# A window-attention and linear-attention block on one core: the last image pair's q moved to another tile, two of its steps moved from GpSimd to VectorE, new instruction orders

## The chip, the core and the metric

The kernel runs on one core of a Trainium2 chip, in one launch, all in float32. Its engines are TensorE (PE: matmuls from SBUF into PSUM), VectorE (DVE), ScalarE (ACT), GpSimd (POOL, which works in SBUF alone) and SyncE (SP), whose queue issues the transfers. Each engine runs its own list of instructions in program order, and semaphores make one wait for another. The metric is the device time in microseconds of one execution. The kernel before takes 760.77 us, the median of three runs.

## What is computed

The input is eight images of 48 channels and 48x48 pixels. Two layers follow one another:

```python
# layer 0: 8x8 windows, 4 heads, then a gated 3x3 convolution
qkv = xw @ qkv_w.T + qkv_b
attn = softmax(q @ k.T / sqrt(12) + bias)
x = x + proj(attn @ v)
a, b = split(conv1x1(x, w1)); g = edge_pad(a * sigmoid(b))
x = x + leaky(conv3x3(g, w2) + b2)
# layer 1: linear attention over all 2304 pixels, 6 heads
x = x + dwconv(x, cpe1); y = ln2d(x)
act_res = silu(conv1x1(y, act_proj)); y = conv1x1(y, in_proj)
t = silu(dwconv(y, dwc)); q, k = elu(t @ qk) + 1; v = t
z = 1 / (q . mean(k) + 1e-6)
attn = (rope(q) @ (rope(k).T @ v)) * z + dwconv(v, lepe)   # lepe: positional convolution
x = x + conv1x1(attn * act_res, out_proj)
x = x + dwconv(x, cpe2)
x = x + fc2(gelu(fc1(ln2d(x))))
```

## The kernel before

Two images make a pair, one in partitions 0 to 47 and one in 64 to 111, so there are four pairs, numbered 0 to 3. Layer 0 walks a pair in six strips of 8 rows, layer 1 in three chunks of 16 rows (768 pixels). A piece of work on one engine for one strip or chunk is a job, written name.pair.number: `at.3.1` is the attention product of pair 3, chunk 1. Five strings, `PE_ORDER`, `ACT_ORDER`, `DVE_ORDER`, `POOL_ORDER` and `SP_ORDER`, list each engine's jobs, and nothing else sets the order. In `PE_ORDER`, `@k` names one of four PSUM slots, and `+n` puts n matmuls of 128x128 in front of the job whose results nobody reads (L853); they fill a stretch in which TensorE would wait.

The jobs of layer 1 that matter here, with their lines in the kernel before:

- `c11` to `c18` (DVE, L1203) add eight taps of the depthwise convolution into `QS`; `ts` (ACT) writes t into `TP`. `kt`, `vt`, `q` (PE) make k, v and q from `TP`.
- `ke` and `ko` (ACT L1020, DVE L1220) turn k's PSUM into `KX`; `kr` (POOL, L1316 and L1323, six instructions) rotates it; `kv` (PE L781) forms the products with v, `ks` (DVE L1236) sums them over chunks, and after the last chunk `kp` and `kk` give the weights `kv_sb`, `km_sb` and `kv2_sb`.
- `qe` and `qo` (ACT L1027, DVE L1226) turn q's PSUM into `Q`. `Q` is part of the tile `QH`, which also holds the hidden layer of the feed-forward part: `qe` of a pair waits for the last `f2` of the pair before, and `ge` (Gelu, L1046) waits for all three `am` of its own pair.
- `qc` and `qs` (POOL, L1334 and L1336, two instructions each) multiply a chunk of q by the cosine table into `LV` and by the sine table into `QS`.
- `dn` (PE L813) and `z` (ACT L1038, L1040) give 1/denominator; `z` overwrites q, so it waits for `qc` and `qs`. `at` (PE L826) needs `qc`, `qs` and `kk`; `az` (DVE L1254) multiplies.
- `c20` (ACT L1010) and `c21` to `c28` (DVE L1213) form the positional convolution of a chunk in `CT`, which has two buffers. The third chunk of a pair thus waits until `op` has read the first one. `am` (DVE L1258) adds attention to it, `ym` (POOL L1368) multiplies by `AR`, and `op` (PE L596) with `oz` (DVE L1262) projects and adds to the image in `XB`.
- `pz` (SP L505) places the image back into the padded tile `XP`; `d3` (PE L606, 36 matmuls, 72 records in the trace) convolves it and needs its own chunk and the next one placed. `x4`, `xc2`, `sq2`, `va2`, `rs2`, `yn2` normalise, `f1x`, `ge`, `f2`, `o` are the feed-forward part, and `st` stores.

Each matmul in float32 leaves two records. ScalarE reloads its function table (L1051) when it goes between Gelu and exponential or logarithm.

## Time and profile before

| | us |
|---|---|
| runs before: median (lowest to highest) | 760.77 (759.55 to 765.72) |
| the profiled execution, timed | 761.57 |
| its span in the trace | 759.7 |
| TensorE / VectorE / ScalarE / GpSimd busy | 723.6 / 506.2 / 465.0 / 298.7 |

The profile's timeline gives a start, a duration, the engine, the line, what is written from what, and a count; `[9.99 <-PE ps L826]` says that the engine stood idle for 9.99 us just before and what ended it. Neighbouring rows of one line are merged, and the start of an instruction may overlap the end of the one before by some 0.08 us. TensorE's busy time holds the filler matmuls of L853 too (63.1 us over the span).

### The profile page before, as it was taken

The numbers are of one execution on the slowest core, as the hardware profiler recorded it, in microseconds if no ns is written. First come the engines' busy times: TensorE is split into PE (matmuls) and PEld (weight loads), VectorE is DVE, ScalarE is ACT, GpSimd is POOL, SyncE is SP. The second block draws the span as 40 slices with busy tenths as digits, with TensorE's granted clock in tenths as the row PEclk, the third lists the DMA queues.
The fourth block names the chain that finished last, engine by engine and source line by source line (L and its number), as shares of the span: only waits on it lengthen the run. The fifth ranks groups of instructions, "written<-read, shape, count | busy, mean of one in ns | idle before, by whom it ended". The sixth has DMA issues, their size and how long they took to land.

```text
span 759.7 us, 19754 instructions
## 1 busy us (share of the span) xinstructions
PE 723.6 (95%) x8464; PEld 462.0 (61%) x8464; DVE 506.2 (67%) x646; ACT 465.0 (61%) x657; POOL 298.7 (39%) x230
## 2 busy tenths in 40 slices
...
GB/s 46 48 75 2 17 17 17 1 2 2 32 17 2 33 16 64 17 18 2 33 16 56 54 19 17 2 3 1 17 17 16 33 17 2 16 33 21 29 17 32
...
## 3 DMA queue, kind: packets, MB, share of 16 engines
...
q10 hardware_dynamic: 512, 0.04, 0.0%
HBM read 4.87 MB, written 3.54 MB: 11 GB/s over the span
## 4 chain that ended last, share of the span: by engine, by line
PE 63%; DVE 22%; POOL 7%; ACT 4%; issue 4%; DMA 0%; SPq 0%; DVEq 0%; ACTq 0%; POOLq 0%
PE ps L606 19%; PE ps L596 7%; DVE QS L1203 7%; PE ps L853 7%; DVE CT L1213 6%; PE ps L697 6%; PE ps L672 4%; PE ps L683 3%; PE ps L843 3%; PE ps L781 2%; PE ps L651 2%; PE ps L660 2%; POOL KX L1323 1%; PE ps L724 1%; POOL KX L1316 1%
## 5 line engine op out<-in xcount | busy, mean ns | idle before, releaser
L1349 POOL TENSOR_TENSOR SC<-SC,mx 128x768 f32<-128x768 f32 x48 | 75.5, 1575 | 191.3 <-DVE mx L1156 191.3
L606 PE MATMUL ps<-XP,wdw 48*64 48x384 f32 x1728 | 144.5, 483 | 1.2 <-POOL XP L1354 0.6
L1213 DVE SCALAR_TENSOR_TENSOR CT<-TP,vec_sb,CT 112x768 f32<-112x768 f32 x96 | 127.8, 1353 | 1.1
L606 PEld LDWEIGHTS ps<-XP,wdw 48*64 48x64 f32 x1728 | 70.1, 132 | 68.5 <-issue 54.8
L1203 DVE SCALAR_TENSOR_TENSOR QS<-XP,vec_sb,QS 112x768 f32<-112x768 f32 x96 | 100.6, 1092 | 1.1 <-ACT QS L1004 0.7
L1152 DVE TENSOR_TENSOR SC<-ps,bias_sb 128x768 f32<-128x768 f32 x48 | 45.8, 954 | 60.4 <-PE ps L672 60.1
L606 PE MATMUL ps<-G,w_sb 48*64 48x384 f32 x864 | 72.5, 484 | 0.0
L697 PEld LDWEIGHTS ps<-vx,PT 128*128 128x128 f32 x576 | 66.3, 192 | 7.8 <-issue 5.0
L697 PE MATMUL ps<-vx,PT 128*128 128x52 f32 x576 | 68.4, 274 | 0.3 <-ACT PT L938 0.3
L853 PEld LDWEIGHTS ps<-ident_sb 128*128 128x128 f32 x484 | 58.5, 199 | 12.8 <-issue 11.6
L853 PE MATMUL ps<-ident_sb 128*128 128x128 f32 x484 | 63.1, 287 | 0.0
L1051 ACT ACT_TABLE_LOAD x48 | 61.6, 1283 | 0.9
L918 ACT ACTIVATE kx<-ps,hmask_sb 112x384 f32<-112x384 f32 x96 | 47.7, 581 | 18.5 <-DVE qw L1143 18.5
L934 ACT ACTIVATE SC<-SC 128x768 f32<-128x768 f32 x48 | 40.4, 846 | 24.3 <-POOL SC L1349 24.1
L606 PEld LDWEIGHTS ps<-G,w_sb 48*64 48x64 f32 x864 | 34.5, 132 | 32.6 <-issue 29.0
L1354 POOL TENSOR_TENSOR XP<-XP,YB 112x768 f32<-112x768 f32 x12 | 22.4, 1866 | 72.7 <-DMA YB<-YF 72.7
L1316 POOL TENSOR_TENSOR KX<-KX,rope_th_sb 98x384 f32<-98x384 f32 x12 | 15.7, 1308 | 89.5 <-DVE KX L1220 89.5
L672 PE MATMUL ps<-kx,qw 48*64 48x256 f32 (+1 forms) x768 | 44.0, 355 | 7.0 <-ACT kx L918 6.6
L1156 DVE TENSOR_REDUCE mx<-SC 128x12 f32<-128x768 f32 x48 | 45.8, 953 | 1.7
L1194 DVE TENSOR_TENSOR LV<-LV,XB 112x768 f32<-112x768 f32 x24 | 25.0, 1041 | 32.1 <-ACT LV L987 32.0
L938 ACT ACTIVATE PT<-ps 128x768 f32<-128x768 f32 x48 | 38.5, 809 | 12.3 <-PE ps L683 12.0
L1368 POOL TENSOR_TENSOR CT<-CT,AR 112x768 f32<-112x768 f32 x12 | 23.2, 1937 | 55.2 <-DVE CT L1258 55.2
...
## 6 DMA issues: line engine op xcount, KB each, us to landing
...
wln_sb<-in_const_dram SPq DMA_DIRECT2D x6, 9.0 KB
```

What stands on the lines that cost most here:

```text
L596: mm = pe.matmul(slot(job)[half(c, HALF), r * BANK:r * BANK + SPX], w[half(r)], src[half(r), c * SPX:(c + 1) * SPX], start=True, stop=True)
L606: mm = pe.matmul(slot(job)[half(c, HALF), r * BANK:r * BANK + SPX], w[half(r), tap * HALF:(tap + 1) * HALF], shifted(t, d * CROWS + c * WI ...
L672: mm = pe.matmul(slot(job)[half(r, HALF), c * BANK + at:c * BANK + at + heads * TOK], qw[n % 2][half(c), w * TOK:(w + 1) * TOK], kx[half(c ...
L697: mm = pe.matmul(o[:, :, hp * 2 * VCOL:(hp + 1) * 2 * VCOL], PT[t // 3][:, k * 128:(k + 1) * 128], va[:, hp, :, w, :], start=True, stop=True)
L853: pe.matmul(slot(job)[:, 0:128], ident_sb[:, :], ident_sb[:, :], start=True, stop=True)
L918: op_ = act.activation(dst[:, h], src, ACT.Identity, scale=head_mask[h])
L1051: act.preload_act_table_set(TABLE[name, i, n])
L1152: dve.tensor_tensor(sc, two(job, 128).rearrange("p b (j m) -> p b j m", m=TOK), bias_sb[:, :].unsqueeze(1).unsqueeze(1).broadcast_to([128, ...
L1156: dve.tensor_reduce(mx[:, (u % NSC) * 12:(u % NSC) * 12 + 12], SC[u % NSC].rearrange("p (j m) -> p j m", m=TOK), AX.X, ALU.max)\
L1203: dve.scalar_tensor_tensor(out=rows16(T0[n]), in0=win, scalar=v(f"dwc_{TAPS[k]}"), in1=rows16(T0[n]), op0=ALU.mult, op1=ALU.add).then_inc( ...
L1213: dve.scalar_tensor_tensor(out=ct, in0=win, scalar=v(f"lepe_{TAPS[k]}"), in1=ct, op0=ALU.mult, op1=ALU.add).then_inc(lepe_step, 1)
L1349: pool.tensor_tensor(sc, sc, bc_last(mx[:, (u % NSC) * 12:(u % NSC) * 12 + 12], TOK), ALU.subtract).then_inc(sub_ready, 1)
```

## The change

Four edits stand beside the new orders.

```diff
+        def q_of(i):
+            return Gp[:, :, :].rearrange("p y x -> p (y x)") if i == PAIRS - 1 else Q
+        def ct(i, n):
+            if (i, n) == (PAIRS - 1, CH - 1):
+                return XP[PAIRS % 2][0:RG].rearrange("p y x -> p (y x)")[:, 0:CPX]
+            return CT[(i * CH + n) % 2]
+        def ct_free(eng, i, n):
+            if (i, n) == (PAIRS - 1, CH - 1):
+                wait_filled(eng, ("d3", i - 1, n))
+            elif i * CH + n >= 2:
+                wait_filled(eng, ("op", (i * CH + n - 2) // CH, (i * CH + n - 2) % CH))
...
                 elif name == "qe":
-                    if i:
+                    if i == PAIRS - 1:
+                        wait_filled(act, ("cv", i, CH - 1))
+                    elif i:
                         wait_filled(act, ("f2", i - 1, CH - 1))
...
                 elif name[:2] == "ge":
-                    act.wait_ge(am_ready, (i + 1) * CH)
+                    if i == PAIRS - 1:
+                        wait_filled(act, ("f2", i - 1, CH - 1))
+                    else:
+                        act.wait_ge(am_ready, (i + 1) * CH)
...
# on VectorE, for pair 3 alone
+                elif name == "ym":
+                    dve.wait_ge(am_ready, kc + 1)
+                    wait_read(dve, ("ac", i, n))
+                    dve.tensor_tensor(ct(i, n), ct(i, n), chunk(AR, n), ALU.mult).then_inc(ym_last, 1)
+                elif name == "qc":
+                    wait_read(dve, ("q", i, n))
+                    wait_filled(dve, ("ac", i, n))
+                    dst = chunk(LV[i % 2], n)
+                    ty, tx = rope_of(n, 0)
+                    dve.tensor_tensor(eight(dst), eight(chunk(q_of(i), n)), ty, ALU.mult).then_inc(qc_half, 1)
+                    dve.wait_ge(qc_half, n + 1)
+                    dve.tensor_tensor(rows16(dst), rows16(dst), tx, ALU.mult).then_inc(qc_last, 1)
...
# one line of an order table, before and after
-    f2.3.2@2+6
+    f2.3.2@3+6
```

Pair 3's q lives in `G` (the gate's padded image, free after that pair's last `cv`), so it no longer shares `QH` with pair 2's feed-forward part. The positional convolution of its last chunk lives in the even pairs' padded image, free after `d3.2.2`, and `c20.3.2` waits for that. `qc.3` and `ym.3` are VectorE's now: nine instructions of 112x768 with both inputs in SBUF. All other work is the same. The order tables are written anew from the first pair on. The filler matmuls go from 242 to 205.

Three places of the new orders follow. First TensorE early in pair 0, around `s2.0.0` (L626 to L630; L655 to L659 after). Before, from `s2.0.0` to the scores `sc0.0.4` (the second L672 group):

```order
L626 MATMUL ps<-vec_sb,wsq_sb 112x1
L627 MATMUL ps<-vec_sb,wsq_sb 112x1
L630 MATMUL ps<-vec_sb,wfc_sb 64x1 x6
L683 MATMUL ps<-ident_sb,SC 128x128 x6
L672 MATMUL ps<-kx,qw 64x128 x4
L672 MATMUL ps<-kx,qw 64x256 x4
L651 MATMUL ps<-XP,wqk_sb 64x192 x8
L697 MATMUL ps<-vx,PT 128x2x26 x12
L660 MATMUL ps<-wv_sb,XW 64x48 x12
L683 MATMUL ps<-ident_sb,SC 128x128 x6
L672 MATMUL ps<-kx,qw 64x256 x4
```

and after (L753 and L754 are the gate's two matmuls `w1`, L744 is `pj`, L701 the scores):

```order
L659 MATMUL ps<-vec_sb,wfc_sb 64x1 x6
L753 MATMUL ps<-XP,wsq_sb 112x384
L754 MATMUL ps<-XP,wsq_sb 112x384
L712 MATMUL ps<-ident_sb,SC 128x128 x6
L744 MATMUL ps<-OT,wproj_sb 64x3x8x8 x4
...
L726 MATMUL ps<-vx,PT 128x2x26 x12
L689 MATMUL ps<-wv_sb,XW 64x48 x12
L753 MATMUL ps<-XP,wsq_sb 112x384
L754 MATMUL ps<-XP,wsq_sb 112x384
L701 MATMUL ps<-kx,qw 64x256 x4
```

Two gate jobs and one projection now stand ahead of `sc0.0.4`, and one transpose (L683) has gone behind it. On VectorE `x1.0.1` and `g.0.0` have moved up behind `s2.0.0`, ahead of `qb.0.4`.

Second, GpSimd in pair 2, from the second k rotation `kr.2.1` on. Before (L1316 and L1323 rotate k, L1334 and L1336 are `qc` into `LV` and `qs` into `QS`, L1354 is `x2.3`):

```order
L1323 TENSOR_TENSOR KX<-KX,rope_tw_sb 98x16x12 x2
L1334 TENSOR_TENSOR LV<-QH,rope_y_sb 112x768
L1336 TENSOR_TENSOR LV<-LV,rope_x_sb 112x768
L1334 TENSOR_TENSOR QS<-QH,rope_y_sb 112x768
L1336 TENSOR_TENSOR QS<-QS,rope_x_sb 112x768
L1354 TENSOR_TENSOR XP<-XP,YB 112x16x48
L1334 TENSOR_TENSOR QS<-QH,rope_y_sb 112x768
L1336 TENSOR_TENSOR QS<-QS,rope_x_sb 112x768
L1334 TENSOR_TENSOR LV<-QH,rope_y_sb 112x768
L1336 TENSOR_TENSOR LV<-LV,rope_x_sb 112x768
L1354 TENSOR_TENSOR XP<-XP,YB 112x16x48
```

and after, from the same first `x2.3` (L1404) on, where L1384 and L1386 are `qc` and `qs`:

```order
L1404 TENSOR_TENSOR XP<-XP,YB 112x16x48
L1384 TENSOR_TENSOR LV<-QH,rope_y_sb 112x768
L1386 TENSOR_TENSOR LV<-LV,rope_x_sb 112x768
L1384 TENSOR_TENSOR LV<-QH,rope_y_sb 112x768
L1386 TENSOR_TENSOR LV<-LV,rope_x_sb 112x768
L1384 TENSOR_TENSOR QS<-QH,rope_y_sb 112x768
L1386 TENSOR_TENSOR QS<-QS,rope_x_sb 112x768
L1404 TENSOR_TENSOR XP<-XP,YB 112x16x48
```

The last `x2.3` stood behind two rotations of q since the one before it; now it stands behind three, and one fewer follows it. On VectorE two convolution steps (`c16.2.2` and `c17.2.2`) that stood ahead of `ko.2.0`, whose result starts this chain, now stand behind it.

Third, VectorE at the end, from the weights `kp.3.0` (L1243, L1245; L1285, L1287 after) to the second projection `oz.3.1`. Before:

```order
L1243 SCALAR_TENSOR_TENSOR kv_sb<-ps,wln_sb 112x2x48
L1245 TENSOR_TENSOR km_sb<-ps,wln_sb 112x2x48
L1249 COPY kv_sb<-ps 112x128
L1254 TENSOR_TENSOR QH<-ps,QH 112x768
L1258 TENSOR_TENSOR CT<-CT,QH 112x768
L1254 TENSOR_TENSOR QH<-ps,QH 112x768
L1258 TENSOR_TENSOR CT<-CT,QH 112x768
L1254 TENSOR_TENSOR QH<-ps,QH 112x768
L1262 SCALAR_TENSOR_TENSOR XB<-ps,vec_sb,XB 112x768
L1213 SCALAR_TENSOR_TENSOR CT<-TP,vec_sb,CT 112x768
L1262 SCALAR_TENSOR_TENSOR XB<-ps,vec_sb,XB 112x768
L1213 SCALAR_TENSOR_TENSOR CT<-TP,vec_sb,CT 112x768 x7
```

and after, the stretch around `kp.3.0` (L1310 and L1312 are `qc.3`, L1255 the convolution steps, L1296 `az`, L1300 `am`, L1304 `ym`):

```order
L1278 TENSOR_TENSOR kv_sum<-ps,kv_sum 113x144
L1310 TENSOR_TENSOR LV<-G,rope_y_sb 112x768
L1312 TENSOR_TENSOR LV<-LV,rope_x_sb 112x768
L1310 TENSOR_TENSOR LV<-G,rope_y_sb 112x768
L1312 TENSOR_TENSOR LV<-LV,rope_x_sb 112x768
L1285 SCALAR_TENSOR_TENSOR kv_sb<-ps,wln_sb 112x2x48
L1287 TENSOR_TENSOR km_sb<-ps,wln_sb 112x2x48
L1255 SCALAR_TENSOR_TENSOR CT<-TP,vec_sb,CT 112x768
L1255 SCALAR_TENSOR_TENSOR XP<-TP,vec_sb,XP 112x768
L1291 COPY kv_sb<-ps 112x128
L1255 SCALAR_TENSOR_TENSOR XP<-TP,vec_sb,XP 112x768 x2
L1296 TENSOR_TENSOR G<-ps,G 112x768
```

Four instructions of `qc.3` stand between the last sum and `kp.3.0`. The eight steps of the last chunk's convolution stood mostly behind `oz.3.1`; now all eight stand ahead of it, between `az`, `am`, `ym` and `oz`. From `az.3.0` (the last row above) to `oz.3.1` there are twelve more instructions, and behind it only `am.3.2`, `ym.3.2` and `oz.3.2`. On TensorE `op.3.2` and `d3.3.1` no longer stand behind the feed-forward part of chunk 0: `d3.3.0`, `d3.3.1`, `xc2.3.0` and `d3.3.2` follow one another, and the three chunks' normalisations and feed-forward parts come after them.

## Rows read from the trace of the kernel before

**Rows 1.** The page's part 4, the chain that ended last, by engine.
```profile
PE 63%; DVE 22%; POOL 7%; ACT 4%; issue 4%; DMA 0%; SPq 0%; DVEq 0%; ACTq 0%; POOLq 0%
```

**Rows 2.** Windows: stretch, then length and each engine's busy us, clock, DMA.
```profile
54.00:60.50 6.50, 6.50 (x64) 4.23 (x67) 5.16 (x9) 4.62 (x10) 2.63 (x2) 0.50 0.00 0
...
400.00:490.00 90.00, 89.88 (x1123) 52.59 (x1116) 33.35 (x49) 57.64 (x83) 18.28 (x12) 1.00 0.13 31
...
538.40:592.00 53.60, 50.96 (x593) 27.20 (x593) 45.61 (x43) 25.24 (x33) 53.10 (x35) 1.00 0.04 12
...
676.00:706.40 30.40, 29.95 (x294) 23.64 (x292) 16.66 (x19) 6.27 (x7) 20.02 (x12) 1.00 0.12 21
706.40:736.00 29.60, 29.60 (x340) 16.45 (x344) 4.87 (x5) 9.04 (x10) 1.82 (x1) 1.00 0.10 21
736.00:759.70 23.70, 19.40 (x198) 12.46 (x188) 3.95 (x4) 12.62 (x14) 0.00 (x0) 1.00 0.10 26
```

**Rows 3.** Timeline, pair 0 around `sc0.0.4` and a gate job: TensorE, then ScalarE.
```profile
52.63 0.88 PE L672 MATMUL ps<-kx,qw 48*64 48x256 f32 x16 [2.40 <-ACT kx L918]
53.95 1.56 PE L672 MATMUL ps<-kx,qw 48*64 48x128 f32 x16
...
65.25 0.81 PE L724 MATMUL ps<-XP,wsq_sb 113*112 113x384 f32 x2
65.90 0.81 PE L725 MATMUL ps<-XP,wsq_sb 113*112 113x384 f32 x2
...
50.50 1.99 ACT L918 ACTIVATE kx<-ps,hmask_sb 112x384 f32<-112x384 f32 x4 [4.53 <-DVE qw L1143]
```

**Rows 4.** Timeline, start of pair 2's chain of rotations: VectorE, then GpSimd.
```profile
527.75 9.74 DVE L1203 SCALAR_TENSOR_TENSOR QS<-XP,vec_sb,QS 112x768 f32<-112x768 f32 x10
538.43 1.01 POOL L1316 TENSOR_TENSOR KX<-KX,rope_th_sb 98x384 f32<-98x384 f32 x1 [14.76 <-DVE KX L1220]
```

**Rows 5.** Timeline, VectorE while GpSimd rotates q of pair 2.
```profile
565.01 11.48 DVE L1213 SCALAR_TENSOR_TENSOR CT<-TP,vec_sb,CT 112x768 f32<-112x768 f32 x5
```

**Rows 6.** Timeline, GpSimd in pair 3.
```profile
665.58 1.01 POOL L1316 TENSOR_TENSOR KX<-KX,rope_th_sb 98x384 f32<-98x384 f32 x1
...
670.25 2.05 POOL L1323 TENSOR_TENSOR KX<-KX,rope_tw_sb 98x192 f32<-98x192 f32 x2
...
673.80 1.81 POOL L1336 TENSOR_TENSOR LV<-LV,rope_x_sb 112x768 f32<-112x768 f32 x1
...
690.42 2.41 POOL L1336 TENSOR_TENSOR QS<-QS,rope_x_sb 112x768 f32<-112x768 f32 x1
```

**Rows 7.** Timeline, VectorE in pair 3.
```profile
661.65 0.94 DVE L1220 SCALAR_TENSOR_TENSOR KX<-KX,ps 98x768 f32<-98x768 f32 x1
675.88 0.31 DVE L1236 TENSOR_TENSOR kv_sum<-ps,kv_sum 113x144 f32<-113x144 f32 x1 [2.03 <-issue]
688.79 0.96 DVE L1254 TENSOR_TENSOR QH<-ps,QH 112x768 f32<-112x768 f32 x1 [9.99 <-PE ps L826]
699.06 1.01 DVE L1262 SCALAR_TENSOR_TENSOR XB<-ps,vec_sb,XB 112x768 f32<-112x768 f32 x1
699.99 7.33 DVE L1213 SCALAR_TENSOR_TENSOR CT<-TP,vec_sb,CT 112x768 f32<-112x768 f32 x7
```

**Rows 8.** Timeline, ScalarE in pair 3.
```profile
743.09 0.84 ACT L987 ACTIVATE LV<-LV 112x768 f32<-112x768 f32 x1
...
745.24 2.48 ACT L1046 ACTIVATE QH<-ps,fc1b 128x768 f32<-128x768 f32 x3
```

**Rows 9.** Timeline, TensorE in pair 3: `d3.3.0`, `d3.3.2`, last `f1x`, last `f2`.
```profile
706.39 6.04 PE L606 MATMUL ps<-XP,wdw 48*64 48x384 f32 x72 [0.45 <-issue]
730.05 5.98 PE L606 MATMUL ps<-XP,wdw 48*64 48x384 f32 x72
749.65 2.12 PE L596 MATMUL ps<-LV,wfc_sb 48*64 48x384 f32 x24
753.23 2.17 PE L843 MATMUL ps<-QH,wfc_sb 64*64 64x384 f32 x24
```

More of the change, by code:

```diff
@@ new lines @@
+    kv.0.2@2 xc.1.0@1 kp.0.0@0 xc.1.1@3 va.1.0@2 dn.0.0@1 dn.0.1@0 dn.0.2@3 kk.0.0@2 ip.1.0@2 at.0.0@1 at.0.1@0
+    at.0.2@2 va.1.1@1 xc.1.2@3 op.0.0@0 ac.1.0@1 va.1.2@2 op.0.1@3 ip.1.1@0 ac.1.1@1 ip.1.2@3+19 d3.0.0@0
+    xc2.0.0@2+5 op.0.2@1 ac.1.2@3 va2.0.0@0 f12.0.0@2+21 f10.0.0@1 f11.0.0@3 d3.0.1@0 f2.0.0@2 xc2.0.1@1
+    d3.0.2@3 vt.1.0@0 vt.1.1@1 xc2.0.2@2 va2.0.1@3 qk.2.0@0 va2.0.2@1 kt.1.0@2 kt.1.1@3 f12.0.1@1 f10.0.1@2
+    f11.0.1@3 sc0.2.0@0 sc1.2.0@2 qk.2.1@3 f2.0.1@1 f12.0.2@0 f10.0.2@2 sc0.2.1@3 f11.0.2@0 kv.1.0@2 f2.0.2@1
@@ new lines @@
+    w1.2.2@2 op.1.1@3 q.1.2@1 av.2.4@0 cv.2.0@3 dn.1.2@2 d3.1.0@1 at.1.2@0 xc2.1.0@3 ot.2.4@2 tr0.2.5@1
+    tr1.2.5@0 va2.1.0@3 pj.2.4@2 w1.2.3@1 op.1.2@0 av.2.5@2 f12.1.0@3 f11.1.0@0 f10.1.0@1 w1.2.4@3 ot.2.5@2
+    f2.1.0@0 d3.1.1@1 pj.2.5@2 d3.1.2@3 xc2.1.1@0 w1.2.5@1 xc2.1.2@2 va2.1.1@3 cv.2.1@0 f11.1.1@1 va2.1.2@2
+    f12.1.1@3 f10.1.1@0 qk.3.0@1 cv.2.2@0 sc1.3.0@2 sc0.3.0@1 f2.1.1@3 f10.1.2@0 f12.1.2@1 f11.1.2@3 qk.3.1@0
+    d0.2.0@1 sc0.3.1@2 f2.1.2@3 xc.2.0@0 tr0.3.0@1 sc1.3.1@2 va.2.0@3 qk.3.2@0 v.3.0@1 tr1.3.0@2 d0.2.1@3
@@ L143 @@
+    c20.3.0 c20.3.1 sq2.2.2 c20.3.2 ge0.2.1 ge1.2.1 rs2.2.2 ke.3.1 ve.3.1 ge2.2.1 ve.3.2 ke.3.2 ge2.2.2 ge1.2.2
+    ge0.2.2 qe.3.0 qe.3.1 qe.3.2 z.3.0 z.3.1 z.3.2 x4.3.0 x4.3.1 sq2.3.0 x4.3.2 sq2.3.1 rs2.3.0 rs2.3.1 sq2.3.2
+    ge2.3.0 ge0.3.0 ge1.3.0 rs2.3.2 ge2.3.1 ge0.3.1 ge1.3.1 ge2.3.2 ge1.3.2 ge0.3.2
 """
@@ L178 @@
-    o.3.1 o.3.2
+    c24.3.1 yn2.2.2 ko.3.1 c25.3.0 ks.3.0 c25.3.1 c26.3.0 c26.3.1 c27.3.0 c27.3.1 ko.3.2 o.2.1 c28.3.0 qo.3.0
+    o.2.2 qc.3.0 ks.3.1 qo.3.1 qo.3.2 ks.3.2 qc.3.1 qc.3.2 kp.3.0 c28.3.1 c21.3.2 kk.3.0 c22.3.2 c23.3.2 az.3.0
+    c24.3.2 am.3.0 c25.3.2 ym.3.0 c26.3.2 az.3.1 c27.3.2 am.3.1 az.3.2 ym.3.1 oz.3.0 c28.3.2 oz.3.1 am.3.2
+    ym.3.2 oz.3.2 yn2.3.0 yn2.3.1 o.3.0 yn2.3.2 o.3.1 o.3.2
 """
```

260 lines of the change are left out of this document (127 added, 133 removed).

## The prediction

> **What bounds the kernel now.** I read the page first, then a table of windows, then the timeline engine by engine. TensorE stands at 95% busy and carries 63% of the chain that ended last, VectorE 22%, GpSimd 7% [rows 1]. That average hides two regimes. Up to about 538 us TensorE has real work in nearly every stretch, so a gap on it is lost for good. From 538 on, chains set the pace: between 538.4 and 592 GpSimd is busy 53.10 of 53.60 us [rows 2], from a first k rotation that had waited 14.76 us for VectorE's `ko.2.0` on [rows 4]. Pair 3 ends the program, with nothing behind it. There the reader is to see what TensorE's 29.95 busy of 30.40 us between 676.0 and 706.4 conceals [rows 2]: it is largely fillers. GpSimd turns q six times in a row, from the end of the last k rotation at 670.25 + 2.05 = 672.3 to 690.42 + 2.41 = 692.83 [rows 6]; VectorE waits 9.99 us for the product behind it [rows 7]. Then the convolution of the last chunk takes VectorE from 699.99 to 707.32 [rows 7].
>
> I cut the end into four stretches of the profiled execution. A: up to the end of `oz.3.1`, 699.06 + 1.01 = 700.07 [rows 7]. B: from there to `d3.3.0` at 706.39, 6.3 us of placing DMAs [rows 9]. C: to the end of `d3.3.2`, 730.05 + 5.98 = 736.03, 29.6 us [rows 9]. D: to the end of the span 759.7, 23.7 us [rows 2].
>
> **The tail, stretch by stretch.**
>
> *Stretch A.* On VectorE `ko.3.2` (661.65 before) now stands behind all steps of two convolutions but one, three steps more than it did [rows 7]. A step beside GpSimd's work costs between 9.74 / 10 = 0.97 us and 11.48 / 5 = 2.3 us [rows 4, 5]; beside the short k rotations I take 1.5, so 4.5 us later. GpSimd took the result only at 665.58 though, 3.0 us after `ko.3.2` had ended at 662.59; so the last k rotation, which ended at 672.3 [rows 6, 7], ends 4.5 - 3.0 us later by this, and with 0.4 for the slower steps of the rotation 1.9, at 674.2. The last sum ended at 675.88 + 0.31 = 676.2 [rows 7]; now it ends at 674.2 + 2.2 for `kv.3.2` + 0.4 = 676.8.
>
> Behind it come four instructions of `qc`, while GpSimd runs `qs.3.1` and `qs.3.2`. A 112x768 operation of VectorE that meets nobody takes 0.96 us [rows 7]: 3.8 us in all. The nearest row of the same kind, two inputs in SBUF beside q rotations, is the five steps in 11.48 us: 2.3 us each, 9.2 us in all, and there GpSimd's second instruction takes 2.41 us, against 1.81 alone [rows 5, 6]. The two take turns. I take the contended price, since q rotations are what run beside it: 676.8 + 9.2 = 686.0. `kp.3.0` 0.5 gives 686.5, `dn` x3, `kk` and its copy (estimate) 3.4 give 689.9, `at.3.0` 1.5 plus latency gives 692.0, `az.3.0` 692.95. Twelve instructions follow, at 9.74 / 10 = 0.97 us each [rows 4], and GpSimd is through by then: 704.6, with a little waiting 705.1. So A ends 5.0 us later than before, though q's path is shorter, because eight convolution steps that stood behind it stand inside it now.
>
> The Trainium skill speaks against this move. "SBUF — State Buffer", section "Who interferes with whom", says that a VectorE instruction with two SBUF inputs contends with a GpSimd instruction that reads SBUF, and that one blocks the other for the whole instruction. By that rule the price is the contended one, as taken here; without it the sum of the tail would be the 6.4 us given below as the other bound. By that rule, the trace's 2.3 us agrees.
>
> *Stretch B.* The same eight placing DMAs after `oz.3.0` and `oz.3.1`; `oz.3.0` ends 2 us ahead of `oz.3.1` instead of 1, so 5.9 instead of 6.3 us, and `d3.3.0` starts at 711.0.
>
> *Stretch C.* Before, `op.3.2`, a normalisation, fillers and the feed-forward part of chunk 0 stood between the three convolutions. Now `am`, `ym`, `op` and `oz` of chunk 2 take about 4 us after `oz.3.1`, and their DMAs, 4 to 5 us more, land while `d3.3.0` runs. So C is three times 5.85, one `xc2` of 0.65 and 0.1: 18.3 us instead of 29.6 [rows 9]. It ends at 729.3. That is 11.3 us saved.
>
> *Stretch D.* What C no longer does comes here. ScalarE sets it: `x4.3.2`, two squares, two `rs2` of 1.75 (two passes, 0.9 and 0.84), three Gelu 2.48, then table load, the third `rs2`, table load and Gelu, with one more load before the first Gelu; a load takes the 1.3 us between 743.93 and 745.24 [rows 8]: 0.1 + 0.9 + 0.7 + 3.5 + 0.8 + 1.3 + 2.5 + 1.3 + 1.8 + 1.3 + 2.5 = 16.7. Two thirds of `f2.3.1` follow (1.4). From the last `f1x` to the end of the last `f2` it is 753.23 + 2.17 - 749.65 = 5.75 us, and from there to the end of the span 4.3 us, as before [rows 9, 2]. Sum 28.1, against 23.7: 4.4 us lost.
>
> Tail: +5.0 - 0.4 - 11.3 + 4.4 = **-2.3 us**. If `qc` met nobody, `kp.3.0` would come about 5 us earlier; then `at` and the copy of `kk` wait for each other and 4.1 us of it arrive at `oz.3.1`: **-6.4 us**. These are the tail's two bounds.
>
> `ym` on VectorE (three times 0.96) is in the twelve; GpSimd's share of it (1.8 each) leaves the path. q in `G` costs nothing by itself: TensorE is through with the gate's convolutions of pair 3 long before the first q rotation at 672.3. It would pay only if `q.3` came before `f2.2.2`, and `qe.3` still stands behind all nine Gelu of pair 2 on ScalarE. The third chunk in `XP` is what lets the convolution into A. The fillers (37 fewer) cost nothing where a wait covers them; where it does not, one is about 0.23 us.
>
> **The start.** TensorE waits 2.40 us before `sc0.0.4`, for ScalarE, which had waited 4.53 us for VectorE behind `s2.0.0` [rows 3]. Now 2.6 us more of TensorE's work (two gate jobs of 65.90 + 0.81 - 65.25 = 1.46 [rows 3], a projection of 0.45, less a transpose of 0.75, these two estimates) stands ahead, and `qb.0.4` comes 1.3 us later behind `x1.0.1` and `g.0.0`. So 1.3 us is gained and a gap of some 1.1 us stays. Right behind the old gap the granted clock falls to 0.50, the 1.2 GHz level, for 6.5 us in which TensorE is busy throughout [rows 2]; the 16 records of a score group take 1.56 us instead of 0.88 [rows 3]. That costs half of 6.5, 3.3 us. Whether a gap of 1.1 us brings the fall the rows do not tell; I take half. Start: **-3.0 us**, bounds -1.3 and -4.6, and nothing if another gap takes its place.
>
> **Pair 2.** Two convolution steps leave the front of `ko.2.0`: -2.1 us on the chain that GpSimd fills from 538. GpSimd's own sum stays. The last `x2.3` comes behind one more q rotation (4.6 us beside VectorE, twice rows 5's 2.3), `d0.3.1` with it; against that, fewer rotations follow. Of this I count +1.1 at `xc.3.1`. Pair 2: **-1.0 us**, bounds -2.1 and +3. The stretch from `kk.2.0` to `c24.3.1` has the same order on VectorE but for one step, so it is carried over at zero.
>
> Sum: -2.3 - 3.0 - 1.0 = -6.3 us on a span of 759.7. The profiled execution was timed at 761.57, 0.8 above the median of 760.77; I take the difference from the median: **754.4 us**.
>
> **The rivals.**
>
> *More than that.* The clock stays up at the start, `qc` and `qs` mesh without taking turns, and pair 2 gives its 2.1: 6.4 + 4.6 + 2.1 = 13.1, 747.7 us. For it: GpSimd stands idle while it waits for `qo.3`, so `qs` may slip. Against it: rows 5.
>
> *Nothing.* A new gap on TensorE before 538 brings a fall of the clock (3.3 us) as at 54 us, and `x2.3.2` costs its 3: 2.3 + 1.3 - 3.3 - 1 = about 0, 758 to 763 us. For it: every place of the orders is new. Against it: the same work stands ahead of most milestones.
>
> *Slower.* TensorE does some 18 us more before pair 3's first strip (`cv.2.1`, the last two `av` and `w1` of pair 2; an estimate from each job's usual length). Its six strips must still be through before `ko.2.0`, and VectorE's part of a strip is some 7.3 us by the same reckoning. If VectorE, which is busy 45.61 of 53.60 us right after [rows 2], cannot catch up and two strips fall behind, 14.6 us are added: 754.4 + 14.6 = 769 us. It decides when the first k rotation of pair 2 comes more than about 14 us after 538.43 [rows 4]. Against it: between 400 and 490 VectorE is busy only 33.35 of 90 us [rows 2].
>
> **The numbers.** Chances: the sum above 0.48, more than that 0.30, nothing 0.14, slower 0.08. About 1%, 7.6 us, is what a measurement of this kernel can tell from no change: below 753.2 is faster, above 768.4 slower. All of the second case and a quarter of the first lie below 753.2: 0.42. The rest of the first and the third: 0.50. The range goes from the second case's end, 747.5, to 762 in the third; the likeliest case alone spans 751 to 757.
>
> **What would show it.** The row of L1310 and L1312 in the tail: four instructions from the last sum to `kp.3.0`, 9 us for the contended price, under 5 for the other. The three convolution groups of pair 3 (L606 before, L635 after) inside 18.3 us, the first 5.9 us after `oz.3.1`. From the end of the third to the end of the span 28 us. A gap of about 1 us before `sc0.0.4`, and the clock in the window behind it. GpSimd's first L1370 row of pair 2 relative to 538.43. I am wrong if A ends later than 5 us behind the old place, measured from `ko.3.0`, or if a new stretch at clock 0.50 shows before 500 us.

## The result: 4.9 us slower

| | us |
|---|---|
| before, median of 19 (lowest to highest) | 761.38 (758.36 to 767.01) |
| after, median of 19 (lowest to highest) | 766.26 (763.12 to 772.22) |
| ratio, 95% interval | 1.0077 (1.0058 to 1.0096) |
| profiled execution of after, timed / its span | 766.26 / 764.4 |
| TensorE / VectorE / ScalarE / GpSimd busy, after | 718.1 / 513.7 / 465.3 / 285.4 |

The forecast was 754.4 us, range 747.5 to 762.0. The result lies outside it and on the other side of no change, though within 1% of it. The single runs of after roughly follow the mean granted clock of TensorE: 763.12 at 0.984, 766.26 at 0.973, 772.20 at 0.969. Here is where that clock is lost, in windows of the changed kernel. The columns are those of [rows 2]; the number third from the end is the granted clock.

```profile
45.00:165.00 120.00, 118.72 (x1507) 84.35 (x1506) 62.81 (x108) 74.30 (x128) 30.70 (x20) 1.00 0.05 12
171.50:181.00 9.50, 9.50 (x38) 7.10 (x38) 5.76 (x12) 1.06 (x4) 0.00 (x0) 0.50 0.00 0
219.00:225.50 6.50, 5.22 (x36) 1.93 (x32) 6.50 (x8) 0.90 (x1) 4.15 (x4) 0.50 0.09 25
253.50:259.50 6.00, 6.00 (x40) 2.63 (x44) 1.83 (x2) 4.24 (x6) 0.00 (x0) 0.50 0.00 0
318.00:324.50 6.50, 6.50 (x68) 4.26 (x68) 5.55 (x6) 3.80 (x5) 6.50 (x8) 0.50 0.01 3
400.00:490.00 90.00, 89.20 (x1093) 48.02 (x1086) 32.37 (x38) 54.89 (x75) 18.43 (x11) 1.00 0.15 35
659.50:666.00 6.50, 6.45 (x42) 6.26 (x44) 5.45 (x7) 5.76 (x7) 0.08 (x1) 0.50 0.01 3
684.50:717.50 33.00, 30.63 (x302) 24.61 (x302) 29.23 (x29) 5.01 (x6) 9.82 (x5) 1.00 0.12 22
717.60:735.90 18.30, 18.30 (x229) 10.81 (x232) 0.00 (x0) 2.50 (x3) 0.00 (x0) 1.00 0.07 13
735.90:764.40 28.50, 23.59 (x251) 13.69 (x242) 5.83 (x6) 18.61 (x21) 0.00 (x0) 1.00 0.13 32
```

At the start, where [rows 2] show 0.50 behind 54 us, the clock stays up. (The window at 318 us has its like before, at 306 us.) But between 165 and 265 us, where the kernel before has none, three stretches stand at 0.50, the 1.2 GHz level. The last three windows are the stretches C and D with the end of A and B, to be held against the last three of [rows 2].

To find the place of a loss one needs a measure that a new order doesn't disturb. I took each TensorE job's usual length in the kernel before, added them up in each kernel's own order, and read from each trace the start of the job at which the sum reaches a value (worked out from the traces, us):

```
sum of work   before   after   difference
   20           40.0    39.0     -1.1
   40           66.5    61.2     -5.3
  140          165.6   160.9     -4.7
  160          190.6   191.2     +0.6
  180          211.4   210.5     -0.9
  200          228.5   238.1     +9.6
  260          300.7   311.7    +11.0
  520          577.0   589.8    +12.9
  540          596.7   605.5     +8.8
  600          670.0   679.7     +9.7
  640          742.5   748.1     +5.6
last job f2     753.2   758.0     +4.7
```

Some 4.5 us are won at the start and 5 in the tail; 15.7 us are lost between 161 and 312 us, in pair 1's last strips and pair 0's k and q, a stretch of which the prediction says nothing. The rows there, VectorE first (three convolution steps, then `x1.1.1` and `x1.1.2`), then TensorE (`pj.1.2`; `q.0.2` and `d0.1.0`), then GpSimd (`x2.1.1`, then the second k rotation), all of after:

```profile
165.37 3.21 DVE L1245 SCALAR_TENSOR_TENSOR QS<-XP,vec_sb,QS 112x768 f32<-112x768 f32 x3
168.61 0.74 DVE L1224 SCALAR_TENSOR_TENSOR XP<-ps,small,XP 112x192 f32<-112x192 f32 x2
...
169.50 0.56 PE L744 MATMUL ps<-OT,wproj_sb 48*64 48x192 f32 x8 [1.28 <-DVE XP L1224]
...
218.69 1.44 PE L793 MATMUL ps<-TP,wlq_sb 49*64 49x384 f32 x8 [1.50 <-DVE kv_sum L1275]
221.41 0.92 PE L635 MATMUL ps<-XP,wdw 48*64 48x384 f32 x4 [1.28 <-DVE KX L1262]
...
214.19 2.39 POOL L1404 TENSOR_TENSOR XP<-XP,YB 112x768 f32<-112x768 f32 x1
221.35 1.72 POOL L1370 TENSOR_TENSOR KX<-KX,rope_th_sb 98x384 f32<-98x384 f32 x1 [4.76 <-DVE KX L1262]
```

and GpSimd's same two jobs before:

```profile
210.26 2.40 POOL L1354 TENSOR_TENSOR XP<-XP,YB 112x768 f32<-112x768 f32 x1
212.63 1.73 POOL L1316 TENSOR_TENSOR KX<-KX,rope_th_sb 98x384 f32<-98x384 f32 x1
```

Before, GpSimd goes from one to the next without a wait. After, it waits 4.76 us for k, because TensorE's `kt.0.1`, which stood ahead of the last gate convolution `cv.1.2` and was reached at 202.65, now stands behind it and is reached at 213.45. In the three rows above TensorE waits, each time for VectorE. The first of them, at 169.50, comes ahead of that swap and has another reason: `pj.1.2` now takes the PSUM slot of `pj.1.1`, two jobs before it, and can start only when VectorE has read that slot (`x1.1.1`), which stands behind one more convolution step than before.

### The profile page after: what moved, and what is told of

It reads as the page before. It is cut to its first block and busy times, and to the rows that moved or that the text cites. A ratio compares the mean times of both kernels' runs of the same rounds, so it can differ in the third digit from the quotient of the medians.

```text
span 764.4 us, 19608 instructions
## 1 busy us (share of the span) xinstructions
PE 718.1 (94%) x8390; PEld 461.8 (60%) x8390; DVE 513.7 (67%) x655; ACT 465.3 (61%) x659; POOL 285.4 (37%) x221
## 5 line engine op out<-in xcount | busy, mean ns | idle before, releaser
L635 PE MATMUL ps<-XP,wdw 48*64 48x384 f32 x1728 | 146.1, 488 | 2.2 <-DVE KX L1262 1.3
L1255 DVE SCALAR_TENSOR_TENSOR CT<-TP,vec_sb,CT 112x768 f32<-112x768 f32 x88 | 120.6, 1397 | 3.9 <-ACT CT L1044 3.2
L635 PEld LDWEIGHTS ps<-XP,wdw 48*64 48x64 f32 x1728 | 72.4, 134 | 69.5 <-issue 52.5
L1245 DVE SCALAR_TENSOR_TENSOR QS<-XP,vec_sb,QS 112x768 f32<-112x768 f32 x96 | 97.5, 1062 | 0.7 <-ACT QS L1039 0.2
L726 PEld LDWEIGHTS ps<-vx,PT 128*128 128x128 f32 x576 | 68.8, 197 | 8.7 <-issue 6.3
L726 PE MATMUL ps<-vx,PT 128*128 128x52 f32 x576 | 70.9, 280 | 0.3 <-ACT PT L973 0.3
L1404 POOL TENSOR_TENSOR XP<-XP,YB 112x768 f32<-112x768 f32 x12 | 24.0, 1999 | 97.0 <-DMA YB<-YF 97.0
L888 PEld LDWEIGHTS ps<-ident_sb 128*128 128x128 f32 x410 | 49.2, 198 | 9.9 <-issue 8.6
L888 PE MATMUL ps<-ident_sb 128*128 128x128 f32 x410 | 52.6, 286 | 0.6 <-ACT QH L1088 0.6
L701 PE MATMUL ps<-kx,qw 48*64 48x256 f32 (+1 forms) x768 | 42.9, 347 | 5.6 <-ACT kx L953 4.0
L1011 ACT ACTIVATE XB<-ps,vec_sb 112x768 f32<-112x768 f32 x12 | 10.8, 897 | 55.8 <-PE ps L635 55.8
L973 ACT ACTIVATE PT<-ps 128x768 f32<-128x768 f32 x48 | 38.2, 808 | 10.2 <-PE ps L712 9.9
```

The lines of the kernel that those rows point to most:

```text
L635: mm = pe.matmul(slot(job)[half(c, HALF), r * BANK:r * BANK + SPX], w[half(r), tap * HALF:(tap + 1) * HALF], shifted(t, d * CROWS + c * WI ...
L701: mm = pe.matmul(slot(job)[half(r, HALF), c * BANK + at:c * BANK + at + heads * TOK], qw[n % 2][half(c), w * TOK:(w + 1) * TOK], kx[half(c ...
L726: mm = pe.matmul(o[:, :, hp * 2 * VCOL:(hp + 1) * 2 * VCOL], PT[t // 3][:, k * 128:(k + 1) * 128], va[:, hp, :, w, :], start=True, stop=True)
L888: pe.matmul(slot(job)[:, 0:128], ident_sb[:, :], ident_sb[:, :], start=True, stop=True)
L1245: dve.scalar_tensor_tensor(out=rows16(T0[n]), in0=win, scalar=v(f"dwc_{TAPS[k]}"), in1=rows16(T0[n]), op0=ALU.mult, op1=ALU.add).then_inc( ...
L1255: dve.scalar_tensor_tensor(out=t, in0=win, scalar=v(f"lepe_{TAPS[k]}"), in1=t, op0=ALU.mult, op1=ALU.add).then_inc(lepe_step, 1)
```

## The experiments

Each kernel below is put together from the two kernels' order tables. At four places every engine's table has, up to there, the same jobs in both kernels, only in another order; so tables can be cut and joined there. The places are about 165, 190, 290 and 600 us. "Edits" are the four of the diff.

| kernel | to 165 | 165 to 290 | 290 to 600 | tail, edits | median (n) | ratio to before, 95% |
|---|---|---|---|---|---|---|
| start_only | new | old | old | old, no | 757.61 (10) | 0.9960 (0.9935 to 0.9985) |
| mid_only | old | new | old | old, no | 774.04 (4) | 1.0152 (1.0083 to 1.0221) |
| mid_back | new | old | new | new, yes | 752.70 (10) | 0.9893 (0.9861 to 0.9925) |
| tail_only | old | old | old | new, yes | 760.93 (10) | 0.9977 (0.9943 to 1.0010) |
| start_tail | new | old | old | new, yes | 756.13 (9) | 0.9930 (0.9906 to 0.9953) |
| no_tail | new | old | new | old, no | 756.48 (8) | 0.9934 (0.9900 to 0.9967) |

The kernel before had medians of 760.94 to 761.88 in these comparisons.

**Where the loss is.** In the stretch that makes mid_only, TensorE's tables differ from `tr0.1.5` (job 122) to `ip.1.0` (job 168). Two parts of it follow, before and after, the second without the slots:

```diff
-pj.1.1@1 ot.1.3@3 w1.1.1@1 pj.1.2@0
+pj.1.1@0 ot.1.3@1 pj.1.2@0
...
-cv.1.1 w1.1.5 vt.0.1 kt.0.1 q.0.1 ac.0.0 cv.1.2 kv.0.0 vt.0.2 kt.0.2 q.0.2 d0.1.0
+cv.1.1 ac.0.0 ac.0.1 vt.0.1 cv.1.2 kv.0.0 vt.0.2 kt.0.1 kt.0.2 q.0.1 q.0.2 d0.1.0
```

> The kernel before with the changed kernel's orders in that same stretch alone, none of the four edits. Theory 'middle': 761.4 + 11 to 16 = 772 to 777 us, with granted clock 0.50 in three stretches between 165 and 265 us. Rival 'edits': 760 to 763 us.

> The changed kernel with the orders of the kernel before between 165 us and 290 us (jobs 122 to 186 of TensorE, and the same stretch on the other engines), all four edits kept. Theory 'middle': the changed kernel lost 15.7 us there, of which the kernel before lost none, so about 766.3 - 15.7 = 751 us. Rival 'edits': the loss comes from the moved products on VectorE or from the last pair's orders; then this stays at 764 to 768 us.

Measured 12.8 us more than before with that stretch alone, and 13.6 us less than after without it. Both ways round the stretch holds the loss, and the four edits are no part of it: mid_only has none of them.

> The kernel before, with the changed kernel's orders for the first 165 us only (its first 121 jobs of TensorE, 119 of ScalarE, 70 of VectorE, the start, pair 0's layer 0 and most of pair 1's), none of the four edits. Theory 'middle': the new start is worth what the two traces show at the same sum of TensorE work, 4.5 us, and nothing gives it back: 757 us against 761.4. Rival 'given back': a later chain (GpSimd's rotations of pair 0) eats it, 760 to 762 us.

3.7 us won, with nothing given back later: at every sum of work from 160 to 480 it is 3.6 to 4.1 us ahead of before.

> The kernel before up to TensorE's job 420 (about 600 us), then the changed kernel's orders with the four edits. Theory 'middle': from the last sum to the end the changed kernel took 79.6 us and the kernel before 83.5, and its pair 2 to 3 stretch another 1 to 4 less, so 761.4 - 4 to - 8 = 753 to 757 us. Rival 'edits': 765 us or more.

0.35 us won in the medians, far less than expected and no more than these runs can tell from nothing. start_tail asks the same with the new start in front:

> The changed kernel's orders for the first 165 us and from 600 us on with its four edits, and the orders of the kernel before between. The start is worth 3.7 us. If the tail is worth 4 us as in the comparison of the traces: 753 us, below both kernels. If the tail's gain is eaten by a fall of the clock at its long wait ahead of dn.3.0, as in the profiled run of tail_only: 757 us. The orders between 290 and 600 us are the only thing that it has unlike mid_back (752.7).

756.13 against start_only's 757.61: 1.5 us. The tail's gain of 4 us in the traces was thus not safe; mid_back against no_tail (below) shows 3.8. The profiled execution of start_tail has a fall of the clock at 681.5 to 689 us, which after's and mid_back's have not.

**Waiting or clock.** If the gaps bring the falls, work put just ahead of them should keep the clock, and the lateness without it shows what the waits alone cost. In front of `pj.1.2` nothing helps, since it waits for its PSUM slot, and so would a filler; the fillers go to the jobs before.

```diff
-    ot.1.3@1    q.0.1@1    q.0.2@0
+    ot.1.3@1+5  q.0.1@1+6  q.0.2@0+5
```

> The changed kernel with 16 filler matmuls more, in front of three jobs just ahead of its gaps at 168 us and at 217 to 221 us, and nothing else moved. Theory 'clock': the gaps bring the falls at 171 us and 218 us, which cost 5 and 3.4 us, and TensorE kept busy keeps the clock: 758 to 761 us. Theory 'waits': the lateness comes from what the new orders wait for (the k rotations), and the clock follows: 764 to 768 us.

759.39 us (10 runs, ratio 0.9990, 0.9957 to 1.0023), 6.9 us less than after, by 16 matmuls whose results nobody reads. The two places, in mid_fill's windows:

```profile
168.00:178.00 10.00, 9.77 (x84) 7.06 (x77) 9.82 (x20) 5.18 (x11) 0.00 (x0) 1.00 0.00 0
214.00:221.00 7.00, 6.33 (x74) 3.57 (x70) 7.00 (x10) 1.80 (x2) 3.75 (x3) 1.00 0.13 37
```

The falls at 171 and 218 us are gone, and the one at 253 too. What is left of the stretch's loss by the sum of work is 6.7 us (from 4.3 ahead to 2.4 behind), the fillers' own time included. So both theories hold for a part: the 6.9 us that the fillers gave back are the least that the clock cost, and the 6.7 that are left are the most that the waits cost.

Two kernels were to split the stretch at 190 us:

> The changed kernel with the orders of the kernel before in the first part of the lost stretch alone (TensorE's jobs 122 to 143, 165 to about 190 us: the end of pair 1's layer 0). If the stretch's loss is the sum of two places, this gives back the 5.3 us that the traces show there, most of it the 10.5 us at clock 0.50 from 171 us on: 761 us. If the falls of the clock are only a by-product that would come at the next gap anyway: 764 to 767 us.

> The changed kernel with the orders of the kernel before in the second part alone (jobs 144 to 186, about 190 to 290 us: pair 0's k and q, GpSimd's rotations). The changed kernel lost 10 us there, GpSimd waiting 4.76 us for the second chunk's k, TensorE 1.50 and 1.28 us for a PSUM slot, and two stretches of 7 us at clock 0.50. Theory: 766.3 - 10 = 756 us. If the first part sets the delay alone: 764 to 767 us.

They measured 773.32 (4 runs) and 763.06 us (10 runs), neither as expected. a_back's trace shows what it measures instead, TensorE at 208 and 215 us:

```profile
208.29 1.56 PE L621 MATMUL ps<-LV,wt_sb 48*64 48x384 f32 x8 [3.93 <-DVE KX L1258]
215.05 1.56 PE L621 MATMUL ps<-LV,wt_sb 48*64 48x384 f32 x8 [5.20 <-DVE G L1227]
```

Two waits that neither parent kernel has: VectorE's list up to the cut had been made for another continuation. b_back has one of 2.82 us. The parts can't be priced one by one this way, and which of the moved jobs in the stretch costs how much stays open.

**The clock held everywhere.** mid_back's ten runs reach from 749.9 us (clock 0.993) to 758.1 (0.984, its profiled one), so one more kernel keeps TensorE at work ahead of its remaining waits:

```diff
# TensorE of mid_back
-    f12.0.1@1     ac.3.1@3    f11.2.1@3    f11.2.2@2    dn.3.0@1+26
+    f12.0.1@1+10  ac.3.1@3+7  f11.2.1@3+6  f11.2.2@2+7  dn.3.0@1+37
# VectorE
-    c26.1.1 o.0.1
+    o.0.1 c26.1.1
```

> mid_back with 41 filler matmuls more, just ahead of the five waits of TensorE that a fall of its granted clock follows (304 to 307, 615, 649, 661 and 683 us), and o.0.1 one place up on VectorE, ahead of the convolution step that took 6.31 us beside GpSimd. Theory 'clock': the three to four falls that are left are worth 2 to 3.4 us each: 746 to 750 us, and the scatter between runs shrinks. If fillers only delay the job behind them: 752 to 756 us.

748.91 us (6 runs, ratio 0.9837, 0.9796 to 0.9878): faster than both kernels. Its windows from 45 to 745 us, then those of mid_back, after and before:

```profile
45.00:745.00 700.00, 678.50 (x8054) 430.05 (x8054) 487.07 (x591) 442.86 (x616) 267.82 (x176) 1.00 0.09 20
```

```profile
45.00:745.00 700.00, 671.36 (x7900) 424.50 (x7904) 486.16 (x592) 440.84 (x614) 266.43 (x176) 0.98 0.08 19
```

```profile
45.00:745.00 700.00, 668.88 (x7804) 424.96 (x7803) 480.12 (x586) 430.10 (x604) 264.02 (x176) 0.97 0.08 19
```

```profile
45.00:745.00 700.00, 678.63 (x7925) 426.36 (x7917) 475.50 (x588) 434.75 (x607) 277.44 (x186) 0.98 0.08 19
```

> The changed kernel with the 16 fillers of mid_fill and the 41 fillers and the one swap of best_fill; its only difference from best_fill is the orders between 165 and 290 us. With the clock held, what is left of the lost stretch is its waits alone: by mid_fill's trace 6.7 us, so 748.9 + 6.7 = 755.6 us. If the stretch's loss was the clock alone: 749 to 751 us.

756.31 us (7 runs): 7.4 us more than best_fill, at clock 0.999 in the profiled execution. So with the clock held the stretch costs 7.4 us, and mid_fill gave back 6.9: 14.3 us together, for 13.6 measured. The 7.4 us are not all waits. These fillers stand in after_fill's stretch and not in best_fill's:

```profile
168.41 1.38 PE L884 MATMUL ps<-ident_sb 128*128 128x128 f32 x10
...
212.36 1.53 PE L884 MATMUL ps<-ident_sb 128*128 128x128 f32 x12
214.75 1.38 PE L884 MATMUL ps<-ident_sb 128*128 128x128 f32 x10
```

They take 4.3 us, partly in place of waits; best_fill has four fillers at `kv.0.2` instead (1.16 us). Nor does the trace of after split evenly: its clock is down for 10.2, 6.8 and 6.8 us there, with TensorE busy for all but 1.7 of these 24 us, which costs some 11 of the 15.7 us (an estimate: half of the busy time). So the waits are worth 4 to 7 us and the clock that falls behind them 7 to 11; no run sets it closer.

**What the edits are worth.** First the whole tail:

> The kernel before (none of the four edits) with the changed kernel's orders up to 165 us and between 290 and 600 us; it is mid_back with the old tail, orders and edits. Against mid_back's 752.7 us: the traces of the two kernels show 79.6 us from the last sum to the end against 83.5, so this is 3 to 5 us slower than mid_back, 756 to 758 us. If the moved work is worth nothing in the median (as start_tail and tail_only hint, 1.5 and 0.4 us): 753 to 754 us.

> no_tail (the old tail, none of the four edits) with the fillers of best_fill except the one at dn.3.0, and the swap. Clock near 1.00. The tail with its edits is worth 6 us at equal clock (three runs of mid_back at 0.993 lie at 750.3, two of no_tail at 756.7): 753 to 755.5 us. If it was worth only the 3.8 us of the medians: 752 to 753 us.

756.48 against 752.70, and 754.42 (4 runs) against 748.91: the tail with its edits is worth 3.8 us, and 5.5 where the clock holds.

```diff
# conv_back: the third chunk's tile, and VectorE's list
-            if (i, n) == (PAIRS - 1, CH - 1):
-                return XP[PAIRS % 2][0:RG]...
             return CT[(i * CH + n) % 2]
# c21.3.2 to c28.3.2 now behind oz.3.1; op.3.2 behind d3.3.0
# c20.3.2 (ScalarE) later; fillers at d3.3.0 13 -> 31, op.3.2 18 -> 6, d3.3.1 0 -> 14
```

> best_fill with the last chunk's positional convolution back in its old tile, so its eight steps on VectorE follow oz.3.1 instead of standing among the steps ahead of it, op.3.2 follows d3.3.0, and fillers cover the waits. Prediction's reckoning: oz.3.1 comes 7.4 us sooner, oz.3.2 only 1 to 2 us later than now, so d3.3.1 starts 1 us sooner to 3 us later than now: 748 to 752 us. The move would be worth 4 us or more only if time here is 753 or above.

757.16 us (8 runs), 8.3 us more than best_fill, against a reckoning of 0 to 3. VectorE in conv_back:

```profile
687.06 1.01 DVE L1308 SCALAR_TENSOR_TENSOR XB<-ps,vec_sb,XB 112x768 f32<-112x768 f32 x1
691.87 1.02 DVE L1308 SCALAR_TENSOR_TENSOR XB<-ps,vec_sb,XB 112x768 f32<-112x768 f32 x1 [3.80 <-PE ps L617]
692.80 8.39 DVE L1247 SCALAR_TENSOR_TENSOR CT<-TP,vec_sb,CT 112x768 f32<-112x768 f32 x8
```

`oz.3.1` (second row) ends at 692.89, only 0.75 us sooner than in best_fill: VectorE waits 3.80 us for `op.3.1`, which stands behind 21 fillers that were sized for the longer list. So up to 3.8 of the 8.3 us belong to these fillers. There is more of the kind further on. `ym.3.2` on VectorE (first row) has `op.3.2`'s input ready at 703.25, but `op.3.2` stands behind `d3.3.0` and six fillers (12 records), and `d3.3.1` behind it runs partly at half the clock:

```profile
702.29 0.96 DVE L1296 TENSOR_TENSOR CT<-CT,AR 112x768 f32<-112x768 f32 x1
...
704.75 1.60 PE L880 MATMUL ps<-ident_sb 128*128 128x128 f32 x12
706.28 0.88 PE L617 MATMUL ps<-CT,wout_sb 48*64 48x384 f32 x8
712.70 7.73 PE L627 MATMUL ps<-XP,wdw 48*64 48x384 f32 x72 [2.22 <-issue]
```

In best_fill `d3.3.1` starts at about 706.1, 6.6 us sooner, and takes 1.7 us less. Of the 6.6 us the fillers of `op.3.1` can make up 3.8 and those of `op.3.2` 1.5. So the tile's own worth may be as little as 1.3 us (an estimate from these rows) and is 8.3 at the most; with fillers and `op.3.2`'s place fitted anew it wasn't run.

```diff
# qc_pool and qc_pool_fill
-DVE:  ... qc.3.0 ... qc.3.1 qc.3.2 kp.3.0        POOL: kr.3.2 qs.3.0 qs.3.1 qs.3.2
+DVE:  ... kp.3.0                                 POOL: kr.3.2 qc.3.0 qc.3.1 qc.3.2 qs.3.0 qs.3.1 qs.3.2
```

> mid_back with the last pair's qc back on GpSimd, ahead of its three qs, and nothing else changed. On VectorE six instructions go, about 10.7 us of work as measured in the changed kernel beside GpSimd, so kp.3.0 comes some 8 us sooner; GpSimd then turns q twelve instructions in a row from the last k rotation on, 20.5 us as in the kernel before against 13.3, so dn.3.0's product and az.3.0 come 5 to 7 us later, and the convolution of the last chunk hides 4 of it: 754 to 758 us against 752.7. If the moved products gain nothing because the two engines take turns: 751 to 753 us.

> best_fill with the last pair's qc back on GpSimd (and fillers at at.3.0 instead of dn.3.0). With the clock held the direct price of the move shows: qc_pool's and mid_back's runs at the same clock lie 1.5 us apart, the traces' chain from ks.3.2 to az.3.0 says 16 us against 14.5: 750 to 751 us against 748.9. If its 5.9 us in the medians were the work itself: 754 to 755 us.

758.58 (12 runs) and 754.75 us (4 runs), 5.9 and 5.8 us more than the kernels with `qc` on VectorE. As with conv_back, not all of it is the move's. `az.3.0` starts 25.0 us behind the start of `f2.2.2` in qc_pool, 24.5 us in mid_back and 23.6 in best_fill, so up to there the homes of `qc` lie 0.5 to 1.4 us apart; and there too VectorE waits 3.53 us for `op.3.1` behind its fillers, and at.3.0 to at.3.2 run at half the clock. One of qc_pool_fill's runs had clock 0.999: 751.98, 3.1 above best_fill's median. Between 3 and 6 us with these fillers; with fillers fitted anew the worth may be less, which wasn't tried.

```diff
# q_in_qh and q_in_qh_fill
-            return Gp[...] if i == PAIRS - 1 else Q
+            return Q
```

with the waits of `qe` and `ge` for pair 3 as for the others.

> mid_back with the last pair's q back in the tile that it shares with the feed-forward part. qe.3.0 stands behind the last Gelu and then waits for f2.2.2, 1.3 to 2.2 us more than before; the k rotations set the pace there, not q. Theory: no difference, 752 to 753.5 us. Rival, the new home is what lets q's chain start in time: 754 to 756 us.

> best_fill with the last pair's q back in the tile shared with the feed-forward part. In best_fill qe.3.0 starts at 658.53, f2.2.2 ends at 659.53 us; so qe waits 1 us more and the qc behind it falls beside GpSimd's long q rotations. Direct delay: 1 to 2 us, 750 to 751 us. If q_in_qh's 4.6 us was the work and not the clock: 753 to 754 us. If q's home is nothing, as forecast: 748.5 to 749.5 us.

757.27 us (12 runs) against 752.70, and 750.28 (4 runs) against 748.91. The second pair, free of the clock's scatter, gives 1.4 us. The kernel before stood 0.7 us higher in the comparison of q_in_qh_fill than in that of best_fill, so the times alone may hold as little as 0.7 us; the trace says about 1. ScalarE in q_in_qh_fill, first `qe.3.0`, then the other two:

```profile
659.55 0.90 ACT L1057 ACTIVATE QH<-ps,minus 112x768 f32<-112x768 f32 x1 [1.13 <-PE ps L874]
662.41 1.69 ACT L1057 ACTIVATE QH<-ps,minus 112x768 f32<-112x768 f32 x2 [1.97 <-PE ps L789]
```

1.13 us of waiting for `f2.2.2` (L874), which best_fill has not: there `qe.3.0` starts at 658.55, `f2.2.2` ends at 659.5.

```diff
-DVE:  ... am.3.0 ... ym.3.0 ... am.3.1 az.3.2 ym.3.1 ... am.3.2 ym.3.2
+DVE:  ... am.3.0 ... am.3.1 az.3.2 ... am.3.2           POOL: ... qs.3.2 ym.3.0 ym.3.1 ym.3.2
```

> best_fill with the last pair's ym back on GpSimd, which is idle there. Each ym takes 1.8 instead of 0.95 us and costs a change of engine, but VectorE's list is three instructions shorter ahead of oz.3.1 and oz.3.2: oz.3.1 comes 0 to 1 us later. 749 to 750.5 us; if VectorE is what bounds there, 748 us.

749.33 us (4 runs), 0.4 more than best_fill: as expected, and less than these runs can tell from nothing.

Taken back one by one from best_fill, the four edits cost 8.3, 5.8, 1.4 and 0.4 us, 16 together, where the whole tail with all four is worth 5.5. So these are not the edits' own worths. Each kernel keeps orders and fillers that were fitted to all four, and for `qc` and the tile the rows above show what that misfit costs.

## Why the prediction was wrong

**The stretch from 165 to 290 us** is the step that failed, by not being there. The prediction sums three places and carries the rest over at zero; in the rival "nothing" it says "every place of the orders is new", and then sets against it that "the same work stands ahead of most milestones". For pair 0's `kt.0.1` that was not so: a gate convolution of 6 us had moved ahead of it; and `pj.1.2` had lost a slot of its own. The whole stretch is worth 12.8 us by mid_only, 13.6 by mid_back; what each of these two moves costs by itself stays open. The rival named the right mechanism, a new gap on TensorE before 538 us that brings a fall of the clock, but allowed for one fall (3.3 us) and no wait; there were three falls and 4 to 7 us of waits. Its range ended at 763, mine at 762. One of the prediction's own signs of being wrong came as written: new stretches at clock 0.50 before 500 us.

**The start**: -3.0 forecast, -3.7 by start_only, within its bounds. The gap of 1.1 us that I expected ahead of `sc0.0.4` is not there. A wait of that size stands further ahead, before `sc1.0.3` (first row), and the row that answers to the first of [rows 3] has none:

```profile
46.74 0.88 PE L701 MATMUL ps<-kx,qw 48*64 48x128 f32 x16 [1.24 <-DVE wdw L1172]
...
53.42 0.88 PE L701 MATMUL ps<-kx,qw 48*64 48x256 f32 x16
```

The half chance for the clock was about right: it holds in after and in start_only, and the profiled execution of mid_back, with the same orders there, falls at 49 us all the same, to 0.51 for 10 us:

```profile
49.00:59.00 10.00, 10.00 (x64) 7.69 (x67) 4.95 (x12) 4.46 (x9) 1.47 (x1) 0.51 0.01 2
```

**Pair 2**: -1.0 forecast; no_tail against start_only, which differ in the orders from 290 to 600 us alone, gives -1.1. That is no confirmation. The difference is within the noise of these two medians, it holds all orders of that stretch, and mid_back against start_tail, which differ in the same orders, gives -3.4. The traces of no_tail and start_only show the two terms of the sum: the first k rotation comes 1.8 us sooner (532.50 for 534.29; -2.1 forecast) and the last `x2.3` 2.9 us later (579.29 for 576.36; about 3 in the rival). The last sum's product `kv.3.2` then ends 0.2 us sooner.

**The tail**: -2.3 forecast, which is -2.9 from the end of the last sum on. From there to the end of the span it was 759.7 - 676.2 = 83.5 us and is 764.4 - 684.8 = 79.6, 3.9 less; the comparisons of kernels give 3.8 and 5.5 with the new orders ahead of 600 us, but 1.5 (start_tail) and 0.4 (tail_only) with the old ones. The terms, on VectorE of after:

```profile
684.51 0.31 DVE L1278 TENSOR_TENSOR kv_sum<-ps,kv_sum 113x144 f32<-113x144 f32 x1 [0.60 <-issue]
684.74 1.28 DVE L1310 TENSOR_TENSOR LV<-G,rope_y_sb 112x768 f32<-112x768 f32 x1
686.05 2.12 DVE L1312 TENSOR_TENSOR LV<-LV,rope_x_sb 112x768 f32<-112x768 f32 x1
688.09 2.56 DVE L1310 TENSOR_TENSOR LV<-G,rope_y_sb 112x768 f32<-112x768 f32 x1
690.69 2.11 DVE L1312 TENSOR_TENSOR LV<-LV,rope_x_sb 112x768 f32<-112x768 f32 x1
692.72 0.24 DVE L1285 SCALAR_TENSOR_TENSOR kv_sb<-ps,wln_sb 112x96 f32<-112x96 f32 x1
...
698.35 0.96 DVE L1296 TENSOR_TENSOR G<-ps,G 112x768 f32<-112x768 f32 x1
...
710.00 1.01 DVE L1316 SCALAR_TENSOR_TENSOR XB<-ps,vec_sb,XB 112x768 f32<-112x768 f32 x1
```

- `qc`: four instructions, 8.1 us, for 9.2 forecast: the contended price, as chosen. Its other bound, 3.8, falls.
- A: from the last sum's end to `oz.3.1`'s end 26.2 us, for 28.3 forecast and 23.9 before. The part behind `az.3.0` is 11.7 us, for 12.1. (By the order table it is thirteen instructions with `oz.3.1`, and two `ym` of the three; `ko.3.2` stands behind all steps but two. None of it moves the sum by more than 1 us.)
- B: `d3.3.0` starts at 717.63, 6.6 us on, for 5.9.
- C: 18.3 us for 18.3, with no gap; ahead of `d3.3.2` one `xc2`, on TensorE of after:

```profile
717.63 11.85 PE L635 MATMUL ps<-XP,wdw 48*64 48x384 f32 x144
729.27 0.86 PE L625 MATMUL ps<-XB,wln_sb 48*64 48x384 f32 x8
729.91 6.03 PE L635 MATMUL ps<-XP,wdw 48*64 48x384 f32 x72
```

- D: 28.5 us for 28.1.

But for these counts the tail was read rightly row by row; its terms come within 2.1 us of what was measured, and its gain is a little larger. One of its remarks falls. q's home was to cost and bring nothing, because "`qe.3` still stands behind all nine Gelu of pair 2"; it does, but the last `f2` ends later still, and the home is worth about 1 us. The third tile, which "is what lets the convolution into A", has no price of its own in the sum; conv_back puts it between 1.3 and 8.3 us, so whether it is the largest of the four edits stays open.

The sum of the measured parts is -3.7 + 12.8 - 1.1 - 3.8 = +4.2 us, for +4.9 measured. Three of these parts are the steps from before over start_only and no_tail to mid_back, so the sum tests only one thing: that the stretch costs nearly as much with all else old (12.8) as with all else new (13.6).

**"Slower"**, my rival on that side, put its price at pair 3's strips. It did not come: GpSimd's first k rotation of pair 2 starts at 546.40, 8 us later than before, no more than the loss that was there already at 240 us.
